# A last layer's means and variances from a rounded sum and its remainder

### What is the reference?

```python
down = relu(einsum('bld,bnd->bln', x, Wd_b) + bd)
z = x + einsum('bln,bdn->bld', down, Wu_b) + bu
mean = mean(z, -1); var = mean(square(z - mean), -1)
out = ((z - mean) * rsqrt(var + 1e-5) * weight + bias + tanh(cond @ lin_w.T + lin_b)) * weight + bias
```

### Which lines change?

The sums over both halves, of z for the mean and of the squares for the variance, are rounded to fp32r by ScalarE (`z_hi`), and the remainder is taken by VectorE (`z_lo`). Two fp32r products with a fp32r copy of the matrix replace the f32 products for the means of chunks 0 to 5 and the variances of chunks 0 to 4. GpSimd adds the two halves of the squares. On TensorE the down product of the second chunk goes ahead of the first mean, its up product ahead of the first variance, and the second chunk's variance is taken in the next step; roots, refinements and the final scaling move with them.

```diff
@@ -606,13 +606,22 @@
                 o = over(k0_lo, "o", [P, 2, HALVES, T], F32)
                 l_mse, l_y0 = over(gb, "l_mse", [P, T], F32), over(gb, "l_y0", [P, T], F32, 2048)
                 l_y15, l_nt = over(norm0.rinv, "l_y15", [P, T], F32), over(norm0.rinv, "l_nt", [P, T], F32, 2048)
+                mean1r = over(hsd, "mean1r", [P, P], F32R)
                 narrow = place("narrow", [P, T], F32, G_AT)
                 zs = place("zs", [P, T], F32, G_AT + 2048)
+                z_hi, z_lo = over(raw_b, "z_hi", [P, T], F32R, 6144), place("z_lo", [P, T], F32R, MX_AT)
                 down_ready, relu_ready, up_ready = sem("b_down"), sem("b_relu"), sem("b_up")
                 z_ready, zs_ready, mean_ready, zc_ready = sem("b_z"), sem("b_zs"), sem("b_mean"), sem("b_zc")
                 zsq_ready, var_ready, l_root, l_newton, zr_ready = sem("b_sq"), sem("b_var"), sem("b_root"), sem("b_newton"), sem("b_zr")
                 out_ready = sem("b_o")
                 sent = [sem("b_sent0"), sem("b_sent1")]
+
+                vs_ready, zh_ready, zl_ready = sem("b_vs"), sem("b_zh"), sem("b_zl")
+                SPLIT_MEANS, SPLIT_VARIANCES = CHUNKS - 2, CHUNKS - 3
+
+                def late_part(u):
+
+                    return {UNITS + 2: 1, UNITS + 3: 3}.get(u)
 
                 def last_part(u):
 
@@ -808,6 +817,9 @@
 
                         def fill(u, j, j_next):
 
+                            if u == 2:
+                                pool.wait_ge(gen_psum, GSTEPS)
+                                nc.gpsimd.tensor_copy(mean1r[:], mean1[:]).then_inc(const_ready, 1)
                             if u == 3:
                                 newton(j)
                                 o_part(2)
@@ -830,6 +842,12 @@
                             if u in (0, 3):
                                 norm_sum(j_next)
 
+                        def variance_sum(c):
+
+                            pool.wait_ge(zsq_ready, c + 1)
+                            pool.wait_ge(zl_ready, c * 2 + 1)
+                            nc.gpsimd.tensor_tensor(zs[:], zsq[:, 0], zsq[:, 1], ALU.add).then_inc(vs_ready, 1)
+
                         def newton_last(c):
 
                             pool.wait_ge(l_root, c * 3 + 3)
@@ -846,8 +864,8 @@
 
                             if ff_part(u - 1):
                                 add_feed_forward(*ff_part(u - 1))
-                            if last and last[0] > 0:
-                                newton_last(last[0] - 1)
+                            if late_part(u) is not None:
+                                newton_last(late_part(u))
                             if j is not None:
                                 newton(j)
                             if before:
@@ -863,7 +881,10 @@
                             if now:
                                 rest(u, 1)
                             if last:
+                                variance_sum(last[0])
                                 newton_last(last[0])
+                            if last and last[1] < SPLIT_VARIANCES:
+                                variance_sum(last[1])
 
                         def close():
 
@@ -1101,6 +1122,19 @@
                                 act.wait_ge(up_ready, c * 2)
                             nc.scalar.activation(narrow[:], bank[3][:], ACT.Relu, bias=vec[:, BD, 0:1]).then_inc(relu_ready, 1)
 
+                        def high_mean(c):
+
+                            act.wait_ge(zs_ready, c + 1)
+                            if c > 0:
+                                act.wait_ge(var_ready, c)
+                            nc.scalar.activation(z_hi[:], zs[:], ACT.Copy).then_inc(zh_ready, 1)
+
+                        def high_variance(c):
+
+                            act.wait_ge(vs_ready, c + 1)
+                            act.wait_ge(mean_ready, c + 1)
+                            nc.scalar.activation(z_hi[:], zs[:], ACT.Copy).then_inc(zh_ready, 1)
+
                         def square_last(c):
 
                             act.wait_ge(zc_ready, c + 1)
@@ -1138,11 +1172,14 @@
                             if now:
                                 exps(u, 0)
                                 exps(u, 1)
+                            if late_part(u) is not None:
+                                root_last(late_part(u))
                             if ff:
                                 high(c, m + 1)
                             if last:
+                                high_mean(last[0])
+                                relu(last[1])
                                 square_last(last[0])
-                                relu(last[1])
                             if ahead:
                                 q_part(u + 1)
                             if before:
@@ -1154,7 +1191,7 @@
                             if ff:
                                 high(c, m + 2)
                             if last:
-                                root_last(last[0])
+                                high_variance(last[0])
                             if ff:
                                 silu(c, m + 3)
                             if ahead:
@@ -1170,11 +1207,14 @@
                             if now:
                                 weights(u, 1)
                             if last:
+                                root_last(last[0])
+                                high_mean(last[1])
                                 square_last(last[1])
                             if last and len(last) > 2:
                                 relu(last[2])
-                            if last:
                                 root_last(last[1])
+                            elif last:
+                                high_variance(last[1])
 
                         def close():
 
@@ -1515,7 +1555,15 @@
                             dve.wait_ge(z_ready, c * 2 + 2)
                             if c > 0:
                                 dve.wait_ge(mean_ready, c)
+                                dve.wait_ge(zl_ready, min(c * 2, SPLIT_MEANS + SPLIT_VARIANCES))
                             nc.vector.tensor_tensor(zs[:], z[:, 0], z[:, 1], ALU.add).then_inc(zs_ready, 1)
+
+                        def low_sums(c, n):
+
+                            dve.wait_ge(zh_ready, c * 2 + n)
+                            if c == 0:
+                                dve.wait_ge(ya_done, UNITS)
+                            nc.vector.tensor_tensor(z_lo[:], zs[:], z_hi[:].bitcast(F32), ALU.subtract).then_inc(zl_ready, 1)
 
                         def center(c):
 
@@ -1542,6 +1590,9 @@
 
                             if ff_part(u - 1):
                                 leave_ff(*ff_part(u - 1))
+                            if late_part(u) is not None:
+                                finish_last(late_part(u) - 1)
+                                low_sums(late_part(u), 2)
                             if now and u > FF_LAG:
                                 maxima(u, 0)
                                 maxima(u, 1)
@@ -1554,8 +1605,6 @@
                             if ff:
                                 low(c, m)
                             if last:
-                                if last[0] > 0:
-                                    finish_last(last[0] - 1)
                                 widen(last[0])
                             if before:
                                 normalize(u - 1, 1)
@@ -1566,7 +1615,10 @@
                             if ff:
                                 low(c, m + 1)
                             if last:
+                                low_sums(last[0], 1)
                                 center(last[0])
+                            if late_part(u) is not None:
+                                finish_last(late_part(u))
                             if ff:
                                 gated_ff(c, m + 2)
                             if j is not None:
@@ -1576,6 +1628,7 @@
                             if ff:
                                 low(c, m + 2)
                             if last:
+                                low_sums(last[0], 2)
                                 widen(last[1])
                             if ff:
                                 gated_ff(c, m + 3)
@@ -1584,13 +1637,12 @@
                             if ff:
                                 low(c, m + 3)
                             if last:
+                                low_sums(last[1], 1)
                                 center(last[1])
                             if j is not None:
                                 norm_low(j)
                             if ahead:
                                 v_part(u + 1)
-                            if last:
-                                finish_last(last[0])
 
                         def leave_and_add(c, half):
 
@@ -1619,6 +1671,7 @@
                         def close():
 
                             leave_and_add(CHUNKS - 1, 1)
+                            finish_last(CHUNKS - 4)
```

(32 more changed lines are left out.)

### What does the profiler show before the change?

How to read it: one execution, slowest core, us unless ns; L and a number is a source line. 1 busy time by engine, 2 the same in 40 slices (tenths; PEclk the granted TensorE clock), 3 DMA queues, 4 the chain that set the end, 5 groups by cost and what they waited for, 6 DMA issues and landing times. The chain is left out here.

```text
span 969.0 us, 22044 instructions
## 1 busy us (share of the span) xinstructions
PE 866.7 (89%) x9085; PEld 657.9 (68%) x9106; DVE 692.9 (72%) x797; ACT 506.7 (52%) x704; POOL 456.3 (47%) x303
## 2 busy tenths in 40 slices
PE   4889999999999887664999999999999988999994
PEld 3656666666666546653787787788778867877782
DVE  6576696776968986864788878888888654465457
ACT  4434343443454446554677766677764652544442
POOL 1351231221213622755766787766786473362231
PEclk9989999999999998776999999999999999999998
DMA  9413334233333234010000000000000006756631
GB/s 298 136 46 111 109 106 132 88 110 109 119 111 121 89 124 163 13 18 7 13 7 9 14 13 13 13 3 12 13 14 13 13 1 145 161 124 149 159 70 66
DMA packets 59788, 73.47 MB, mean 76 GB/s; under 512 B 20720, under 2 KB 45296, under 8 KB 59120
## 3 DMA queue, kind: packets, MB, share of 16 engines
q1 hardware_dynamic: 59696, 72.15, 26.6%
HBM read 46.57 MB, written 21.36 MB: 70 GB/s over the span
## 5 line engine op out<-in xcount | busy, mean ns | idle before, releaser
L389 PE MATMUL bank<-norm_hi,ff_hi 128*128 128x512 f32 x256 | 110.7, 432 | 11.7 <-DVE f_h L1438 10.8
L888 ACT ACTIVATE g<-bank 128x512 f32<-128x512 f32 x64 | 38.3, 598 | 153.1 <-PE bank L391 153.0
L391 PE MATMUL bank<-norm_hi,ff_lo 128*128 128x512 f32 x256 | 100.9, 394 | 0.0
L390 PE MATMUL bank<-norm_lo,ff_hi 128*128 128x512 f32 x256 | 100.8, 394 | 0.0
L1214 DVE TENSOR_TENSOR h<-bank,g 128x512 f32<-128x512 f32 x64 | 44.2, 690 | 76.5 <-PE bank L391 76.2
L758 POOL TENSOR_TENSOR pT_lo<-pr,pT_hi 128x1024 bf16<-128x1024 f32 x32 | 78.6, 2460 | 26.5 <-ACT pT_hi L997 26.5
L391 PE MATMUL bank<-norm_hi,k_lo 128*128 128x512 f32 (+1 forms) x256 | 88.4, 345 | 0.0
L1438 DVE TENSOR_TENSOR f_h<-bank,f_g 128x512 f32<-128x512 f32 x64 | 43.8, 685 | 56.5 <-PE bank L391 53.4
L1443 DVE TENSOR_TENSOR f_lo<-f_h,f_hi 128x512 fp32r<-128x512 f32 x64 | 71.5, 1117 | 12.2 <-ACT f_hi L1019 12.1
L389 PEld LDWEIGHTS bank<-norm_hi,ff_hi 128*128 128x128 f32 x256 | 48.7, 190 | 28.4 <-DVE f_h L1438 15.8
L389 PE MATMUL bank<-norm_hi,k_hi 128*128 128x512 f32 x128 | 62.4, 488 | 4.8 <-DVE up_lo L401 2.4
(11 more groups left out here) (229 smaller groups left out, 2616.6 us busy)
## 6 DMA issues: line engine op xcount, KB each, us to landing
raw_a<-in_genW SPq DMA_DIRECT2D x64, 256.0 KB
generated<-raw_b SPq DMA_DIRECT2D x32, 512.0 KB, 3.0
wd<-generated SPq DMA_DIRECT2D x16, 512.0 KB, 5.4
wu<-generated SPq DMA_DIRECT2D x16, 512.0 KB, 7.0
x<-in_xT SPq DMA_DIRECT2D x8, 512.0 KB, 13.5
vB<-vT SPq DMA_DIRECT2D x64, 64.0 KB, 2.2
out_T<-o SPq DMA_DIRECT2D x16, 256.0 KB, 2.3
raw_a<-in_upT SPq DMA_DIRECT2D x4, 512.0 KB, 8.0
```

The costliest lines, as they stand in the source:

```text
L389: nc.tensor.matmul(out_, w_hi, hi, start=start, stop=False)
L390: nc.tensor.matmul(out_, w_hi, lo, start=False, stop=False)
L391: return nc.tensor.matmul(out_, w_lo, hi, start=False, stop=stop)
L888: nc.scalar.activation(g[:, m % 2], bank[2 * (m % 2)][:], ACT.Gelu).then_inc(g_ready, 1)
```

### What were the times without the change?

| what | us |
|---|---|
| median of 3 runs (lowest, highest) | 971.56 (968.04, 974.23) |
| profiled execution's own time | 970.54 |
| its span | 969.0 |
| TensorE busy | 866.7 (89% of the span) |
| VectorE, ScalarE, GpSimd busy | 692.9, 506.7, 456.3 |
| mean of silu into f_g, rounding into f_hi (ScalarE) | 0.598, 0.629 |
| mean of product into f_h, remainder f_lo (VectorE) | 0.685, 1.117 |
| TensorE busy between 838 and 860 us | 22.00 of 22.00 |
| TensorE busy between 860 and 880 us | 18.69 of 20.00 |
| TensorE busy between 950 and 969 us | 4.89 of 19.00 |

### What happened to the run time?

New time over old: 1.0277, so slower.

The changed kernel took 998.26 us (median of 4 runs, 995.06 to 999.74) against 970.12 us (median of 4) for the kernel before, timed beside it: 1.0277 times as long, 95% interval 1.0248 to 1.0306. It is slower by 28 us. The ratio is worked out from the single runs; the two medians alone would give 1.029.

The account below looks back on a forecast made before the run. TensorE was taken as the chain from the adapter's first to the last feed-forward product, a VectorE tail behind it keeping its parts. Credit 11.7 us, debit 35, net +23, trimmed to +22: 993.5 us, range 980 to 1003.

Parts of the forecast that it names:

- Six split means and five split variances save 8.6 us of TensorE: TensorE's products: six means fall from 0.86 to 0.24 us, five variances from 1.72 to 0.47, together 8.6 us saved.
- The reordering removes 3.1 us of waits: TensorE ahead of the tail: about 3.1 of the 3.7 us that means wait for their sums go.
- The second mean of each step waits 8, 7 and 3.7 us: TensorE behind the last gate product: idle until ScalarE's queue and the remainder are done, 19 us over three steps.
- The first mean waits 0.5, 3.5 and 3.5 us: TensorE at each step's first mean: the late root stands before its rounding in steps two and three; 7.5 us together.
- The first variance waits 5.5 us: First step, past the up product: its sum stands on GpSimd behind norm operations of 2.3 and 1.9 us; 5.5 us.
- The variances of chunks 2 and 4: TensorE at the other two first variances, in steps two and three: each waits 1.5 us.
- All waits together are 35 us: The debit: all waits of TensorE for split means and variances, 35 us, against a credit of 11.7 us.
- The trim of the net from +23 to +22 us: Whole kernel: credit 11.7 and debit 35 us net to +23, lowered to +22 for overlaps.
- The prediction's other way: Split chains finish under the reordered down and up products; only the credit stays, about 960 us; faster by over 1%: 0.05.

### Why the prediction came true in direction and size, and where its sum was off

The prediction was 993.5 us (980 to 1003) with 0.87 for slower by over 1%; the kernel took 998.26 us. Forecast was +22 us, measured +28.1.

**The main cause.** A split mean or variance (two fp32r products, of the rounded sum and of its remainder) needs a rounding by ScalarE and a remainder by VectorE before TensorE may go on, and both stand in queues behind other work, some of which itself waits for TensorE. From the start of chunk 0's first down product to that of chunk 7's last, the stretch in which TensorE sets the time, it waited 28.1 us for these remainders (3.2 us for the plain sums before; that the loss of the whole kernel is 28.1 us too is chance). With the new order kept and the f32 products put back the kernel took 967.01 us, faster than before (ratio 0.9956): so the splits cost 31.3 us and the order nothing. The stretch says how: 119.3 us with the order alone, less 8.6 of cheaper products, plus 28.1 of waits, leaves 11.8 us to reach the 150.6 measured. That rest is TensorE working at the lower clock behind the waits: its busy time is 11.5 us above 110.7 (119.3 - 8.6), and fell by 9 us where added products kept it at work in the waits.

Point by point:

- *Six split means and five split variances save 8.6 us of TensorE.* The split pair of products starts 0.23 us apart and ends TensorE's turn after 0.47 us at full clock, as assumed (a variance at 875.26 us: its two products and the next start at 875.26, 875.49 and 875.73). At the lower clock the pair takes about 1.0 us. The saving is there, but buried.
- *The reordering removes 3.1 us of waits.* With the order alone, none was left in the stretch: 3.2 us. Right.
- *The second mean of each step waits 8, 7 and 3.7 us, because its rounding stands on ScalarE behind the inverse root of the first chunk.* Measured 7.55, 6.61 and 3.09. Right, and shown: with only the rounding moved ahead of that root they were 3.73, 2.86 and none, and the kernel took 986.9 us.
- *The first mean waits 0.5, 3.5 and 3.5 us, the latter two because the root of the chunk before stands ahead of its rounding.* Measured none, 2.63 and 2.63: 2.2 us too much. The trace has the root in that place (ScalarE, from 881.37 us, the rounding at 885.09), but no run moved it.
- *The first variance waits 5.5 us, because its sum stands behind two norm operations on GpSimd.* Measured 5.58. Right, and shown: with the sum put ahead of them it waited 1.58.
- *The variances of chunks 2 and 4, the first of their steps, wait 1.5 us each.* In the change they do not wait. The detour was about as tight as forecast, for with the second means' waits shortened (the kernel of 986.9 us) they waited 0.15 and 0.58 us, and 1.79 and 1.78 us where TensorE was kept at the full clock; but after a late mean TensorE ran much of the gate product at the lower clock (12 products in 4.3 us, from 935.9 to 940.3, against 2.8 us at 0.234 each) and arrived later.
- *All waits together are 35 us.* Measured 28.1: they were over-sized by 7 us. The trim of the net from +23 to +22 us for overlaps rested on no row.
- *The missing term is the clock.* The sum priced every product at its full-clock time. Granted over the stretch was 0.89 of full: the products behind most waits show 0.63 us at 1.2 GHz instead of 0.40 at 2.4 GHz. With products without use put into the waits the clock stayed at 0.99 and TensorE's own busy time was 9 us shorter, though only 6 us of the stretch came back, since other waits grew by 3.3 us. The Trainium skill, page "TensorE: Matmul & The Clock Gate", section "What's actually happening", says that the throttled state is the default and activity releases it; by that, the trace agrees (0.59 of full as the mean from 860.8 to 866 us, behind an idle 7.55 us, 1.00 from 866 on). The two errors, 7 us too much waiting and some 12 us of lower clock left out, made most of the difference between +22 and +28. They point in opposite ways, so that the total came this close is in part luck: with the waits as measured and no clock term the same sum gives about +16. Behind the stretch 1.7 us more were lost, where the last variance's four recorded products took 3.62 us (1.98 before). The order alone has most of that too (25.3 us behind the stretch, against 23.8 before and 25.5 in the change), so it is no matter of the splits.

The prediction's other way, that the remainders are ready under the reordered products and no wait appears, held for five of the eleven splits only.

What I did not foresee even after the trace was that the split variances alone would do it: with the means in f32 the kernel took 999.72 us, as slow as the change. The variances' waits, 5.6 us in the change, grew to 20.2 us (5.55, 4.35, 3.99, 3.44, 2.85), since the late means had hidden them. TensorE was also at the lower clock for longer: the granted clock over the stretch was 0.85. With only the means split it took 996.36 us, with the change's 22.5 us of means' waits. So neither kind of split is "the" cause: either is enough by itself, and only without both is the loss gone.

### What carries over to other kernels?

A cheaper product that needs its operand prepared by other engines saves its own passes only if that preparation fits under what TensorE still has to do ahead of it; count the detour in every queue it passes, with what stands in front of it there, before counting the passes. Here 8.6 us of passes were bought with 28.1 us of waits. Add to each wait what TensorE loses behind it at the lower clock, here 0.4 us for every us waited in the change and 0.9 where only the variances were split. And take a wait out of such a chain only on the expectation that the next detour, hidden until then, shows up: removing one of two split kinds gave back less than 3 of 31 us (ratios 1.0273 and 1.0251 against 1.0277).

### What did the runs show of the hardware?

- The lower clock does not follow from the length of a wait alone. Behind waits of 2.63 us the first product took 0.47 us in the change, with the clock falling only some 0.6 and 1.3 us later, and 0.77 us in the kernel with only the means split. One wait of 1.79 us, in the kernel with the others filled, was followed by the lower clock too. The five waits of 2.85 to 5.55 us of the kernel with only the variances split cost more busy time (130.9 us against 119.3 - 6.2 = 113.1, so 17.8 us) than the six waits of the change, which are longer in total (11.5 us: 122.2 against 110.7). What the clock costs was thus not in proportion to the time waited; why it came back later there was not tested.
- A VectorE remainder over 128x512 took 0.69 us alone and 2.38 us where it started 0.44 us into a GpSimd operation of 2.28 us (the kernel with the first sum ahead of the norm); it ended 0.54 us after GpSimd's. The second means' remainders in the change, 1.34 us each beside a GpSimd operation of 1.27 us, ended 0.54 us after it too. The Trainium skill, page "SBUF — State Buffer", section "Who interferes with whom", says that the port pair VectorE and GpSimd share is an exclusive lock; this row agrees with it, as the VectorE operation ends about its own length after the other. The 1.7 us that it lost are the rest of the first variance's wait, 1.58 us.
